# A whole transformer layer on eight cores: expert biases by matmul, smaller casts, earlier x tiles, and attention values kept beside ones

## The chip, the cores and the metric

The kernel runs on the 8 NeuronCores of one Trainium2 chip, one batch element a core, with no traffic between cores. The metric is the device time of the slowest core in microseconds. All rows are of the slowest core of one profiled execution.

## The reference

For each of 8 batch elements x is [2048, 1024]; all arithmetic is fp32.

```python
xn = layernorm(x)
# attention branch, 16 heads of 64
h  = rms_norm(xn) * ln1
q, k = unit(h @ Wq), unit(h @ Wk);  v = h @ Wv      # unit: per head, by 1/sqrt(sum of squares)
a  = softmax(where(causal, (q @ k.T + rel_bias[bucket]) * scale, -1e6))
y  = (a @ v) @ Wo + xn
z  = relu((rms_norm(y) * ln2) @ W1) @ W2 + y        # hidden 4096
# expert branch: gate of 10, top 2; experts 8 and 9 are null
out_e = sum over chosen true experts e of  w_e * (xn @ expert_w[e] + expert_b[e])
return x + z + out_e
```

The first query sees no key, so its row of `a` is even over all keys (the mean of v).

## The kernel before

Each core's program has five queues that are ordered by hand: `sync_prog`, `pool_prog`, `pe_prog`, `dve_prog`, `act_prog` for SyncE, GpSimd, TensorE, VectorE and ScalarE. Each is one straight list of instructions; semaphores join them. Work stands in five stages.

1. Start. 16 tiles of x (128 rows) come in two buffers; moments, the normalized rows (`rows`), transposes (`turn`), the gate. GpSimd issues the casts of Wq, Wk, Wv (fp32 in HBM to bf16) and, four a tile, the 64 casts of the expert weights into scratch memory.
2. Projections: 96 units of 8 matmuls (Q, K, V; 128x512 output), x tiles 4 to 15 woven in. VectorE computes the gate: the places of the chosen rows in slices of 128 rows (`gate_rows`, `gate_places`), then TensorE's 32 small products at unit 95 give the row numbers `idS` with which rows are gathered.
3. Attention: 320 steps, (head pair c, block b of 512 queries, key tile kt). A step is `scores(n+1)` (two products of 64 rows, K^T by Q, beside each other, and the bias products near the diagonal), then some parts of the expert pieces, then `values(n-1)`: four products of 64 columns, v for two heads into bank 4, ones for two heads into bank 5 (the sums). ScalarE makes the exponentials. At the end of each of 32 blocks `block_out` copies both banks into `yd` (L1407), takes the reciprocal, and GpSimd multiplies (`y_mul`). The 138 pieces (46 slices: a transpose piece T and two product pieces O of 8 matmuls each) are spread over the steps by `_spread`. GpSimd gathers rows (`xg_load`), weights and biases of a slice's expert (`wm_load`, `Bm`), and issues the casts of W1 and W2, 1 MB of bf16 each, one every 20 steps.
4. Output product, 16 tiles: TensorE multiplies by Wo; ScalarE makes `xnb` from the x tile `xo`; VectorE adds (`y_out`, L1451: yt) and normalizes (`y_norm`, L1459); GpSimd adds yt into `xo` (L588); SyncE stores it as accscr and loads the next `xo` into one of four buffers.
5. Feed-forward, 4 blocks of 512 rows: 256 matmuls with W1, 256 with W2. GpSimd gathers expert rows (`gr`), VectorE adds them.

The loop on SyncE in stage 4 sets when `xo` tiles come:

```python
for t in range(NTT):
    ...
    e.wait_ge(pool_r, t + 1)
    e.dma_start(acc_d[...], xo[t % 4][:, :]).then_inc(st_r[t % 4], 16)
    if 2 <= t and t + 2 < NTT:
        e.wait_ge(st_r[(t + 2) % 4], 16 * ((t + 2) // 4))
        xo_load(t + 2)
```

Tiles 0 to 3 are loaded ahead of it. VectorE's order is `y_out(t+1)`, `y_norm(t)`; GpSimd's add of tile t waits for `dve_yt` and the load.

Of the kernel before, what the change touches and what calls it, by code (L numbers as in the profile page):

```python
# [118 lines left out]
def _spread():  # L119


    first, behind = 12, 40
# [18 lines left out]
def build_nc():  # L141
# [22 lines left out]
    w2_d = nc.dram_tensor("w2scr", [8, 128, 4 * D], BF16, kind="Internal")  # L164
# [40 lines left out]
    bix = sb("bix", (128, NGR), U32)  # L205
    zero = sb("zero", (128, 8), F32)
    M0 = nc.sbuf_base + 31 & ~31
# [7 lines left out]
    VtL = [at(f"vtl{t}", (128, D), BF16, (32 + 2 * t) * KB) for t in range(NTT)]  # L215
# [9 lines left out]
    xt = [at(f"xt{i}", (128, D), F32, (168 + 4 * i) * KB) for i in range(2)]  # L225
# [4 lines left out]
    GO = [194 * KB]  # L230

# [45 lines left out]
    Pt = [at(f"pt{i}", (128, 512), BF16, (128 + i) * KB) for i in range(8)]  # L277
    yd = [at(f"yd{i}", (128, 1024), F32, (136 + 4 * i) * KB) for i in range(2)]
    vsum = at("vsum", (1, D), F32, 136 * KB)
    Xb = at("xb", (128, H * 256), BF16, 144 * KB)  # L280
    ln2r = at("ln2r", (128, D), F32, 196 * KB)

    Bm = [at(f"bm{i}", (128, D), F32, (120 + 4 * i) * KB) for i in range(2)]
    XG = [at(f"xg{i}", (128, D), BF16, (200 + 2 * i) * KB) for i in range(2)]
# [13 lines left out]
    W1R = at("w1r", (128, 8 * HID), BF16, 80 * KB)  # L298
    W2R = [at(f"w2r{i}", (128, 4 * D), BF16, (32, 40, 48, 56, 144, 152, 64, 72)[i] * KB)
# [7 lines left out]
    ld_x = [sem(f"ld_x{i}") for i in range(2)]  # L307
# [4 lines left out]
    ld_xb = sem("ld_xb")  # L312
# [3 lines left out]
    ld_xg = [sem(f"ld_xg{i}") for i in range(2)]  # L316
    ld_wm = [sem(f"ld_wm{i}") for i in range(2)]
    ld_bm = [sem(f"ld_bm{i}") for i in range(2)]
# [37 lines left out]
    def sync_prog(e):  # L356
        e.dma_start(xt[0][:, :], x_d[0:128, :]).then_inc(ld_x[0], 16)
        e.dma_start(xt[1][:, :], x_d[128:256, :]).then_inc(ld_x[1], 16)
        e.dma_start(gwS[:, :], w_d["gw"][:, :]).then_inc(ld_c, 16)
        e.dma_start(EsS[:, :], w_d["E"][:, :]).then_inc(ld_c, 16)  # L360
        e.wait_ge(pool_set, NPSET)
        e.dma_start(A(yg_d, NROW * D, [[8, 128], [1, 8]]), zero[:, :]).then_inc(st_z, 16)
        for t in range(2, NTT + 2):
# [4 lines left out]
            if t < NTT:  # L368
                e.wait_ge(dve_xn, t - 1)
                e.dma_start(xt[t % 2][:, :], x_d[t * 128:(t + 1) * 128, :]  # L370
                            ).then_inc(ld_x[t % 2], 16)
# [4 lines left out]
            if t == 8:  # L376
# [3 lines left out]
        e.wait_ge(pe_u, 72)  # L380
        e.dma_start(A(Xb, 0, [[H * 256, 128], [256, H], [1, 256]]),
                    A(scr_d, 0, [[1, 128], [CP, H], [1, 256]])).then_inc(ld_xb, 16)
# [22 lines left out]
        e.wait_ge(cv_1, 64)  # L405
        e.wait_ge(cv_2, 128)
        e.wait_ge(pe_qk, NST)
        e.wait_ge(pool_y, 40)
        for i in range(4):
            k = W1_LATE[i]  # L410
            e.dma_start(W1R[:, k * HID:(k + 1) * HID], w1_d[i, :, :]).then_inc(ld_w1b, 16)

# [4 lines left out]
        for t in range(NTT):  # L417
            if t >= 8 and t % 2 == 0:
                w2_load(t // 2 - 4)
# [6 lines left out]
        e.wait_ge(pe_wo, NTT)  # L426
        for i in range(4, 8):
            w2_load(i)
# [21 lines left out]
    NPSET = 22  # L450

    def pool_prog(e):
# [6 lines left out]
        e.memset(epsc[:, 3:4], RMS_EPS * LN_EPS).then_inc(pool_set, 1)  # L459
        e.iota(s2i[:, :], [[1, 2], [0, 64]], channel_multiplier=0, **low).then_inc(pool_set, 1)  # L460
# [16 lines left out]
        e.tensor_scalar(pblk[:, :], iota_p[:, :], 64.0, None, ALU.is_ge).then_inc(pool_set, 1)  # L477
        e.memset(gsm[:, :], 0.0).then_inc(pool_set, 1)
        e.memset(bas[:, :], 0.0).then_inc(pool_set, 1)
        e.wait_ge(ld_c, 16 * NCONST)  # L480
        e.wait_ge(ld_x[0], 16)
        e.wait_ge(ld_x[1], 16)
        for i, nm in enumerate(("Wq", "Wk", "Wv")):
            W, s = (WQ, WK, WV)[i], (ld_wq, ld_wk, ld_wv)[i]
            for k in range(8):
                e.dma_start(W[:, k * D:(k + 1) * D], w_d[nm][k * 128:(k + 1) * 128, :]
                            ).then_inc(s, 16)

        for t in range(NTT):
# [3 lines left out]
            e.tensor_scalar(xr[t % 2][:, :], xt[t % 2][:, :], mv[:, 2 * t:2 * t + 1],  # L493
                            rstd[:, t:t + 1], ALU.subtract, ALU.mult).then_inc(pool_xr, 1)
            for i in range(4 * t, 4 * t + 4):
# [6 lines left out]
        def xg_load(s):  # L502
            if s >= 2:
                e.wait_ge(pe_m, P_T[s - 2] + 1)
            e.indirect_dma_start(XG[s % 2][:, :], None, xn_d[:, :],  # L505
                                 bass.IndirectOffsetOnAxis(ap=idS[:, s:s + 1], axis=0)
                                 ).then_inc(ld_xg[s % 2], 16)

        def wm_load(g):
# [5 lines left out]
            if g >= 2:  # L515
                e.wait_ge(dve_m, P_O[2 * g - 3, 1] + 1)
            e.indirect_dma_start(Bm[g % 2][:, :], None, w_d["eb"][:, :],
                                 bass.IndirectOffsetOnAxis(ap=bix[:, g:g + 1], axis=0)
                                 ).then_inc(ld_bm[g % 2], 16)

        def w1_load(k):
            e.dma_start(W1R[:, k * HID:(k + 1) * HID], w_d["W1"][k * 128:(k + 1) * 128, :]
                        ).then_inc(ld_w1, 16)

        def w1_cast(i):
            k = W1_LATE[i]
            e.dma_start(w1_d[i, :, :], w_d["W1"][k * 128:(k + 1) * 128, :]).then_inc(cv_1, 16)

        def w2_cast(i):
            e.dma_start(A(w2_d, i * 512 * D, [[4 * D, 128], [D, 4], [1, D]]),  # L530
                        A(w_d["W2"], i * 512 * D, [[D, 128], [128 * D, 4], [1, D]])
                        ).then_inc(cv_2, 16)

# [987 lines left out]
```

## Time and profile before

| | us |
|---|---|
| median of 3 runs | 1437.81 (1436.3 to 1441.31) |
| profiled execution, its own time | 1438.07 |
| its span on the slowest core (core 1) | 1436.5 |
| spans of the other cores | 1406.5 to 1431.4 |
| TensorE busy | 1265.5 (88%) |
| ScalarE busy | 646.6 (45%) |
| VectorE busy | 510.4 (36%) |
| GpSimd busy | 334.4 (23%) |
| granted TensorE clock, mean of core 1 | 0.964 |

The busy time of an engine is the union of its instructions; a matmul's duration includes its way through the array, so its cost in a stream is the distance between starts. "Granted clock" is the share of full speed (2.4 GHz) that TensorE had.

### The profile page before, as it was taken

The page shows a single profiled execution, that of the slowest core. Times are in us where ns is not written, and L with a number is a line of the kernel's source. Part 1 is how long each engine was busy: PE and PEld are TensorE (multiplying, and loading weights), DVE is VectorE, ACT ScalarE, POOL GpSimd, SP SyncE. Part 2 cuts the span into 40 slices and gives each one's busy share as a digit, 9 for nine tenths or more (in the row PEclk, how much of TensorE's full clock was granted, in tenths as well). Part 3 has the DMA queues.
Part 4 walks back from the last instruction along what each step waited for, and adds up shares of the span by engine and source line. Part 5 has one row for each costly group of instructions (what it writes and reads, how often), then busy time and mean ns, then how long its engine had stood idle before and what let it go on. Part 6 is the DMA issues. An engine that isn't in the chain of part 4 may idle for free.

```text
span 1436.5 us, 20806 instructions; the slowest of 8 cores (1406.5 to 1436.5 us)
## 1 busy us (share of the span) xinstructions
PE 1265.5 (88%) x7078; PEld 526.4 (37%) x7078; DVE 510.4 (36%) x588; ACT 646.6 (45%) x1172; POOL 334.4 (23%) x334
## 2 busy tenths in 40 slices
PE   1687999968999989988986999678999999999998
PEld 0343444422333333323332333333444444444443
DVE  2345454653444434523443443565112012002002
ACT  1373566526666756654754662565301300300310
POOL 7443433011222322323231220442101001001000
PEclk9999999979999999999998999899999999999999
DMA  8999998026778897898999785767314113213203
GB/s 155 180 139 143 141 150 115 11 80 163 214 197 225 210 230 171 227 204 194 236 193 205 185 178 171 272 241 266 105 53 152 32 44 121 70 43 119 74 30 103
DMA packets 59017, 216.98 MB, mean 151 GB/s; under 512 B 7010, under 2 KB 9114, under 8 KB 53796
## 3 DMA queue, kind: packets, MB, share of 16 engines
q0 software_dynamic: 33728, 131.09, 46.4%
q1 hardware_dynamic: 24804, 84.54, 17.4%
q8 instruction: 62, 1.02, 0.3%
q14 instruction: 39, 0.32, 0.1%
q10 hardware_dynamic: 384, 0.02, 0.0%
HBM read 212.45 MB, written 74.47 MB: 200 GB/s over the span
## 4 chain that ended last, share of the span: by engine, by line
PE 68%; DMA 14%; DVE 7%; issue 6%; ACT 3%; POOL 3%; ACTq 0%; DVEq 0%; SPq 0%; POOLq 0%
PE ps L906 15%; PE ps L889 15%; PE ps L796 9%; DMA xg<-xnscr,idS 7%; PE ps L766 5%; PE ps L691 5%; PE ps L745 5%; PE ps L771 3%; DMA xt<-x 2%; PE ps L753 2%; DMA xo<-x 2%; DVE yd L1407 2%; PE ps L685 2%; PE psh L793 1%; PE ps L634 1%
## 5 line engine op out<-in xcount | busy, mean ns | idle before, releaser
L1019 ACT ACTIVATE pt<-ps,fb 128x512 bf16<-128x512 f32 (+3 forms) x640 | 359.6, 620 | 209.5 <-PE ps L753 109.0
L796 PE MATMUL ps<-wm,xgt 128*128 128x512 bf16 x736 | 210.2, 389 | 17.3 <-DVE og L1425 9.7
L889 PE MATMUL ps<-yn,w1r 128*128 128x512 bf16 x1024 | 223.3, 381 | 0.0
L906 PE MATMUL ps<-w2r,h 128*128 128x512 bf16 x1024 | 221.7, 379 | 0.0
L1074 ACT ACTIVATE h<-ps 128x512 bf16<-128x512 f32 x128 | 76.3, 597 | 308.5 <-PE ps L889 308.5
L1425 DVE TENSOR_TENSOR og<-ps,bm 128x512 f32<-128x512 f32 x92 | 62.3, 678 | 236.8 <-PE ps L796 227.3
L889 PEld LDWEIGHTS ps<-yn,w1r 128*128 128x128 bf16 x1024 | 100.5, 98 | 121.1 <-issue 1.6
L906 PEld LDWEIGHTS ps<-w2r,h 128*128 128x128 bf16 x1024 | 100.2, 98 | 120.9
L766 PE MATMUL ps<-pt,vtl 128*64 128x512 bf16 (+3 forms) x640 | 122.3, 378 | 15.5 <-DVE yd L1407 13.8
L598 POOL DMA_INDIRECT gr<-ygscr,gix x32 | 30.7, 959 | 397.0 <-DVE ro L1477 387.3
L745 PE MATMUL ps<-q,k 64*128 64x512 bf16 (+3 forms) x640 | 117.3, 363 | 5.8 <-DVE idS L1372 3.5
L771 PE MATMUL ps<-pt,ones 128*64 128x512 bf16 (+3 forms) x640 | 115.4, 356 | 0.0
L1477 DVE SCALAR_TENSOR_TENSOR ro<-gr,wk,ro 128x1024 f32<-128x1024 f32 x32 | 41.1, 1285 | 206.8 <-DMA ro<-accscr 116.3
L1412 DVE RECIPROCAL yd<-yd 128x512 f32<-128x512 f32 x32 | 107.3, 3353 | 3.3
L493 POOL TENSOR_SCALAR xr<-xt,mv,rstd 128x1024 bf16<-128x1024 f32 x16 | 65.0, 4060 | 115.3 <-ACT rstd L939 115.2
L796 PEld LDWEIGHTS ps<-wm,xgt 128*128 128x128 bf16 x736 | 60.9, 99 | 80.2 <-issue 53.5
L505 POOL DMA_INDIRECT xg<-xnscr,idS x46 | 45.0, 979 | 168.2 <-PE psh L793 160.8
L766 PEld LDWEIGHTS ps<-pt,vtl 128*64 128x64 bf16 x640 | 36.2, 107 | 126.2 <-issue 120.2
L1485 DVE TENSOR_TENSOR ro<-ps,ro 128x1024 f32<-128x1024 f32 x16 | 19.5, 1220 | 175.5 <-PE ps L906 175.5
L745 PEld LDWEIGHTS ps<-q,k 64*128 64x128 bf16 x640 | 31.0, 93 | 122.4 <-issue 120.0
L512 POOL DMA_INDIRECT wm<-wescr,wix x23 | 22.6, 982 | 202.9 <-PE ps L796 125.7
L685 PE MATMUL ps<-wvS,xT 128*128 128x512 bf16 x256 | 64.5, 399 | 4.9 <-DVE q L1137 4.9
(179 smaller groups left out, 1298.7 us busy)
## 6 DMA issues: line engine op xcount, KB each, us to landing
ygscr<-og SPq DMA_DIRECT2D x46, 512.0 KB
wescr<-ew POOLq DMA_DIRECT2D x64, 256.0 KB, 31.4
xt<-x SPq DMA_DIRECT2D x16, 512.0 KB, 17.3
w2scr<-W POOLq DMA_DIRECT2D x8, 1024.0 KB
xo<-x SPq DMA_DIRECT2D x16, 512.0 KB, 5.7
accscr<-xo SPq DMA_DIRECT2D x16, 512.0 KB, 3.1
w2r<-w2scr SPq DMA_DIRECT2D x8, 1024.0 KB, 8.6
ro<-accscr SPq DMA_DIRECT2D x16, 512.0 KB, 3.2
```

The lines of the kernel that those rows point to most:

```text
L493: e.tensor_scalar(xr[t % 2][:, :], xt[t % 2][:, :], mv[:, 2 * t:2 * t + 1], rstd[:, t:t + 1], ALU.subtract, ALU.mult).then_inc(pool_xr, 1)
L685: m = e.matmul(bank[:, 0:512], X[:, k * 512 + (c // 2) * 128:k * 512 + (c // 2 + 1) * 128], WV[:, k * D + (c % 2) * 512:k * D + (c % 2 + 1 ...
L691: m = e.matmul(bank[:, 0:512], W[:, k * D + c * 128:k * D + (c + 1) * 128], X[:, k * 512:(k + 1) * 512], start=(k == 0), stop=(k == 7))
L745: m = e.matmul(pb[2 * (n % 2) + j][:, q0:512], K16[c][64 * j:64 * j + 64, kt * 128:(kt + 1) * 128], Q16[c][64 * j:64 * j + 64, b * 512 + q ...
L766: e.matmul(pb[4][64 * j:64 * j + 64, q0:512], VtL[kt][:, c * 128 + 64 * j:c * 128 + 64 * j + 64], Pt[(2 * n + j) % 8][:, q0:512], start=(k ...
L771: m = e.matmul(pb[5][64 * j:64 * j + 64, q0:512], ones[:, 0:64], Pt[(2 * n + j) % 8][:, q0:512], start=(kt == 0), stop=(kt == 4 * b + 3))
L796: m = e.matmul(pb[6 + i % 2][:, 0:512], XGT[s % 2][:, k * 128:(k + 1) * 128], Wm[s // 2 % 2][:, k * D + hf * 512:k * D + (hf + 1) * 512], ...
L889: i = e.matmul(pb[FB[j % 4]][:, 0:512], W1R[:, k * HID + j * 128:k * HID + (j + 1) * 128], YN16[:, k * T + b * 512:k * T + (b + 1) * 512], ...
L906: i = e.matmul(pb[4 + (u % 2) * 2 + hf][:, 0:512], H16[hk][:, o * 128:(o + 1) * 128], W2R[hk // 4][:, hk % 4 * D + hf * 512:hk % 4 * D + ( ...
L1019: e.activation(Pt[u % 8][:, q0:512], pb[2 * (n % 2) + j][:, q0:512], AF.Exp, bias=fb[:, h:h + 1]).then_inc(act_exp, 1)
L1074: e.activation(H16[j][:, :], pb[FB[j % 4]][:, 0:512], AF.Relu).then_inc(act_h, 1)
L1412: e.reciprocal(yd[p][:, 512:1024], yd[p][:, 512:1024]).then_inc(dve_rc, 1)
```

## The change

Several edits in one:

- Values: v is held as `Vt`; GpSimd copies, per head pair, v of head 0, 64 columns of ones (written once) and v of head 1 side by side into `Va`. `values` then makes one product of 128 columns per head: [v0 | 1] into bank 4, [1 | v1] into bank 5. `block_out` copies four quarters (64 partitions by 512), so that values and sums stand as before. Exponentials have 6 buffers instead of 8.
- Expert biases: no gather of biases and no add in the pieces (`og` is a plain copy). The weights of a row's two experts, split in high and low bf16 parts, are laid out as `cwp` (24 columns a tile), transposed to `CWT`, and multiplied with the split biases `EBt` in the output product's stage (`biases(t)`, into banks 4 and 5). VectorE adds the result into `xo` (`y_biases`), and GpSimd's add waits for that.
- The output product uses two pairs of banks instead of three.
- The gate's 32 products of places move from unit 95 into step 5 of attention, with the second `gate_places` behind the last unit; pieces start at step 16 instead of 12.
- x tiles 2 and 3 are loaded at once (four buffers at first); Wq's casts go ahead of GpSimd's setup and none of the weights waits for the constants; the expert weights' casts start with tile 4.
- Casts of W1, W2 and Wo are of 256 KB, one every five steps; the second half of W2 is no longer cast to scratch but loaded from W2 at the end of the output product's stage.
- Three buffers for gathered rows instead of two; the bias bands `Xb` of a head pair are loaded pair by pair.
- The first four `xo` tiles are loaded two slices earlier; the wait for the last expert stores moves from ScalarE's first `y_xn` to VectorE's `y_out(1)`.

The core of the diff:

```diff
@@ sync_prog
+        x_load(0)
+        x_load(1)
...
+        x_load(2)
+        x_load(3)
...
-            if i == P_O[NSL - 1, 0]:
+            if i == P_O[NSL - 3, 1]:
                 for t in range(4):
                     xo_load(t)
...
         for t in range(NTT):
-            if t >= 8 and t % 2 == 0:
-                w2_load(t // 2 - 4)
             e.wait_ge(pool_r, t + 1)
@@ pool_prog
-            for i in range(4 * t, 4 * t + 4):
+            for i in range(max(0, t - 4) * 16 // 3, max(0, t - 3) * 16 // 3):
...
+        def va_copy(c, g):
+            e.tensor_copy(A(Va, g * 768, [[NTT * 192, 128], [192, 4], [128, 2], [1, 64]]),
+                          A(Vt, g * 4 * D + c * 128, [[NTT * D, 128], [D, 4], [64, 2], [1, 64]])
+                          ).then_inc(pool_va, 1)
...
+            c, r = n // SPP, n % SPP
+            if c < 7 and r in (30, 34, 38):
+                e.wait_ge(pe_pv, n - 2)
+                va_copy(c + 1, (r - 30) // 4)
+            if c >= 1 and r == 2:
+                e.wait_ge(pe_pv, n - 2)
+                va_copy(c, 3)
...
-            if n % 20 == 10:
...
+            if n % 5 == 0:
...
         for t in range(NTT):
             e.wait_ge(dve_yt, t + 1)
-            e.wait_ge(ld_xo[t % 4], 16 * (t // 4 + 1))
-            e.wait_ge(act_xn, t + 1)
+            e.wait_ge(dve_xb, t + 1)
             e.tensor_tensor(xo[t % 4][:, :], xo[t % 4][:, :], yt[t % 2][:, :], ALU.add
                             ).then_inc(pool_r, 1)
+
+        e.wait_ge(pe_b, NTT)
+        for i in range(4, 8):
+            w2_load(i)
@@ pe_prog
+            if kt % 4 == 0:
+                e.wait_ge(pool_va, 4 * c + kt // 4 + 1)
             if kt == 0 and n:
-                e.wait_ge(dve_yc, 4 * c + b)
+                e.wait_ge(dve_yc, 4 * (4 * c + b))
...
             for j in range(2):
-                e.matmul(pb[4][64 * j:64 * j + 64, q0:512],
-                         VtL[kt][:, c * 128 + 64 * j:c * 128 + 64 * j + 64],
-                         Pt[(2 * n + j) % 8][:, q0:512],
-                         start=(kt == 0), stop=(kt == 4 * b + 3))
-            for j in range(2):
-                m = e.matmul(pb[5][64 * j:64 * j + 64, q0:512], ones[:, 0:64],
-                             Pt[(2 * n + j) % 8][:, q0:512],
+                m = e.matmul(pb[4 + j][:, q0:512],
+                             Va[:, kt * 192 + 64 * j:kt * 192 + 64 * j + 128],
+                             Pt[(2 * n + j) % 6][:, q0:512],
                              start=(kt == 0), stop=(kt == 4 * b + 3))
...
+            if n == 5:
+                places()
+            if n in (6, 7):
+                weights_turn(n - 6)
...
+        def biases(t):
+
+            if t >= 1:
+                e.wait_ge(dve_xb, t)
+            for hf in range(2):
+                i = e.matmul(pb[4 + hf][:, 0:512], CWT[:, t * 128:(t + 1) * 128],
+                             EBt[:, hf * 512:(hf + 1) * 512], start=True, stop=True)
+            i.then_inc(pe_b, 1)
@@ dve_prog
-            e.tensor_copy(yd[p][:, :], ps[:, 2048:3072]).then_inc(dve_yc, 1)
-            e.wait_ge(dve_yc, n + 1)
+            for j in range(2):
+                r, z = slice(64 * j, 64 * j + 64), slice(64 - 64 * j, 128 - 64 * j)
+                e.tensor_copy(yd[p][r, 0:512], pb[4 + j][r, 0:512]).then_inc(dve_yc, 1)
+                e.tensor_copy(yd[p][r, 512:1024], pb[4 + j][z, 0:512]).then_inc(dve_yc, 1)
+            e.wait_ge(dve_yc, 4 * (n + 1))
...
+            if t == 1:
+                e.wait_ge(st_yg[0], 16 * ((NSL + 1) // 2))
+                e.wait_ge(st_yg[1], 16 * (NSL // 2))
...
+        def y_biases(t):
+            e.wait_ge(pe_b, t + 1)
+            e.wait_ge(act_xn, t + 1)
+            e.wait_ge(ld_xo[t % 4], 16 * (t // 4 + 1))
+            e.tensor_tensor(xo[t % 4][:, :], ps[:, 2048:3072], xo[t % 4][:, :], ALU.add
+                            ).then_inc(dve_xb, 1)
+
         e.wait_ge(ld_ln2, 16)
         y_out(0)
         for t in range(NTT):
             if t + 1 < NTT:
                 y_out(t + 1)
             y_norm(t)
+            y_biases(t)
```

## Rows read from the trace of the kernel before

**Rows 1.** Windows of core 1: PE, PEld, DVE, ACT, POOL busy; granted clock; DMA share; GB/s.

```profile
250.00:310.00 60.00, 45.94 (x216) 20.60 (x214) 41.22 (x106) 27.54 (x46) 0.00 (x0) 0.84 0.05 10
310.00:891.00 581.00, 519.46 (x3370) 181.69 (x3369) 238.04 (x219) 359.59 (x640) 147.57 (x156) 0.96 0.84 200
891.00:991.00 100.00, 73.59 (x390) 35.07 (x388) 61.56 (x33) 57.72 (x96) 43.39 (x17) 0.91 0.74 256
```

**Rows 2.** Timeline of TensorE, one step of attention: start us, us, what, idle before.

```profile
566.44 0.82 PE L796 MATMUL ps<-wm,xgt 128*128 128x512 bf16 x3
567.19 0.41 PE L766 MATMUL ps<-pt,vtl 128*64 128x512 bf16 x2
567.43 0.38 PE L771 MATMUL ps<-pt,ones 128*64 128x512 bf16 x2
567.74 0.39 PE L745 MATMUL ps<-q,k 64*128 64x512 bf16 x2
568.07 0.39 PE L796 MATMUL ps<-wm,xgt 128*128 128x512 bf16 x1
```

**Rows 3.** Waits of TensorE from 303 to 891 us: total us, times, longest.

```profile
PE psh L793 <- DMA xg<-xnscr,idS: 25.2, 5, 12.0
PE ps L766 <- DVE yd L1407: 13.8, 26, 1.2
```

**Rows 4.** Timeline of the output product's stage, its tiles' chain.

```profile
913.99 1.23 DVE L1451 TENSOR_TENSOR yt<-ps,xnb 128x1024 f32<-128x1024 f32 x1 [3.64 <-PE ps L863]
...
927.72 3.14 POOL L588 TENSOR_TENSOR xo<-xo,yt 128x1024 f32<-128x1024 f32 x1 [2.68 <-DVE yt L1451]
...
933.27 1.28 DVE L1459 SCALAR_TENSOR_TENSOR y<-yt,r2c,ln2r 128x1024 bf16<-128x1024 f32 x1
...
936.10 1.24 ACT L1027 ACTIVATE xnb<-xo,nmr,rstd 128x1024 f32<-128x1024 f32 x1 [2.37 <-DMA xo<-x]
...
939.14 2.34 POOL L588 TENSOR_TENSOR xo<-xo,yt 128x1024 f32<-128x1024 f32 x1 [2.38 <-DVE yt L1451]
939.23 3.33 DVE L1459 SCALAR_TENSOR_TENSOR y<-yt,r2c,ln2r 128x1024 bf16<-128x1024 f32 x1 [0.36 <-ACT r2c L1041]
...
948.93 1.24 ACT L1027 ACTIVATE xnb<-xo,nmr,rstd 128x1024 f32<-128x1024 f32 x1 [3.44 <-DMA xo<-x]
```

**Rows 5.** Timeline of VectorE in the first 40 us.

```profile
17.76 1.19 DVE L1115 TENSOR_TENSOR xT<-xf,ln1c 128x1024 bf16<-128x1024 f32 x1
37.68 1.29 DVE L1097 BATCH_NORM_STATS2 bst<-xt 128x6 f32<-128x512 f32 x2 [18.73 <-DMA xt<-x]
```

**Rows 6.** Timeline of TensorE, the first projection.

```profile
57.88 5.71 PE L691 MATMUL ps<-xT,wqS 128*128 128x512 bf16 x16
```

**Rows 7.** Timeline of TensorE, last projections and first scores.

```profile
296.43 3.57 PE L685 MATMUL ps<-wvS,xT 128*128 128x512 bf16 x8 [4.89 <-DVE q L1137]
303.14 2.61 PE L720 MATMUL ps<-rA,rB 128*128 128x92 bf16 x32 [3.14 <-DVE rB L1290]
...
309.70 0.61 PE L745 MATMUL ps<-q,k 64*128 64x512 bf16 x2 [3.52 <-DVE idS L1372]
```

**Rows 8.** Weight loads of the attention loop by form: busy us, mean ns.

```profile
L796 PEld LDWEIGHTS ps<-wm,xgt 128*128 128x128 bf16 x736 | 60.9, 99 | 80.2 <-issue 53.5
...
L766 PEld LDWEIGHTS ps<-pt,vtl 128*64 128x64 bf16 x640 | 36.2, 107 | 126.2 <-issue 120.2
```

**Rows 9.** Timeline of VectorE at a block's end.

```profile
559.24 1.23 DVE L1407 COPY yd<-ps 128x1024 f32<-128x1024 f32 x1 [2.20 <-PE ps L771]
```

**Rows 10.** Timeline of VectorE, a copy of one partition.

```profile
317.54 0.68 DVE L1396 COPY vsum<-ps 1x512 f32<-1x512 f32 x1 [6.06 <-PE ps L810]
```

**Rows 11.** Timeline of TensorE behind two idle stretches.

```profile
667.89 0.59 PE L796 MATMUL ps<-wm,xgt 128*128 128x512 bf16 x2 [2.22 <-DVE og L1425]
...
785.37 0.64 PE L766 MATMUL ps<-pt,vtl 128*64 128x512 bf16 x2 [0.15 <-DVE yd L1407]
```

**Rows 12.** Timeline of TensorE, start of the unbroken feed-forward part.

```profile
991.22 6.69 PE L889 MATMUL ps<-yn,w1r 128*128 128x512 bf16 x24
```

More of the change, by code:

```diff
@@ L119, in _spread @@
 def _spread():
-    first, behind = 12, 40
+    first, behind = 16, 40
     room = [0.4 + 1.66 * (512 - first_query(b, kt)) / 1000 if n >= first else 0.0
@@ L306, in build_nc @@
     ld_c = sem("ld_c")
-    ld_x = [sem(f"ld_x{i}") for i in range(2)]
+    ld_x = [sem(f"ld_x{i}") for i in range(4)]
     st_xr = [sem(f"st_xr{i}") for i in range(2)]
@@ L311, in build_nc @@
     ld_fb = sem("ld_fb")
-    ld_xb = sem("ld_xb")
+    ld_xb = [sem(f"ld_xb{i}") for i in range(2)]
+    pool_one, pool_va = sem("pool_one"), sem("pool_va")
     ld_wq, ld_wk, ld_wv = sem("ld_wq"), sem("ld_wk"), sem("ld_wv")
@@ L425, in sync_prog @@
                 xo_load(t + 2)
-        e.wait_ge(pe_wo, NTT)
-        for i in range(4, 8):
+        for i in range(4):
             w2_load(i)
@@ L540, in pool_prog @@
         e.wait_ge(dve_id, 2)
-        for s in range(2):
+        for s in range(3):
             xg_load(s)
@@ L814, in mean, with places, weights_turn @@
                 m.then_inc(pe_vs, 1)
-        e.wait_ge(dve_id, 2)
+        def places():
+            e.wait_ge(dve_g, NG)
+            e.wait_ge(dve_vs, 2)
+            for t in range(2 * NTT):
+                m = e.matmul(pb[7][:, 0:2 * NSL],
+                             rB[t // NTT][:, t % NTT * 128:(t % NTT + 1) * 128],
+                             rA[t // NTT][:, t % NTT * 2 * NSL:(t % NTT + 1) * 2 * NSL],
+                             start=(t == 0), stop=(t == 2 * NTT - 1))
+            m.then_inc(pe_id, 1)
+        def weights_turn(hf):
+            e.wait_ge(dve_w, 7)
+            if hf == 0:
+                e.wait_ge(dve_vs, 3)
+            else:
+                e.wait_ge(dve_id, 2)
+            for t in range(8 * hf, 8 * hf + 8):
+                o = (6 + hf) * 1024 + t % 8 * 128
+                m = e.transpose(psh[0:24, o:o + 128], cwp[:, t * 24:(t + 1) * 24], iden_b[:, :])
+            m.then_inc(pe_cw, 1)
         scores(0)
@@ L871, in pe_prog @@
                 yn_tr(t - 2)
+            if t == 1:
+                e.wait_ge(dve_yc, 128)
+            if t >= 1:
+                biases(t - 1)
+        biases(NTT - 1)
         for b in range(4):
@@ L1113, in cols @@
                 e.wait_ge(pe_u, 24 * (b - 1))
+            if t == 4:
+                e.wait_ge(pool_xr, 4)
             e.wait_ge(act_xf, 2 * (t + 1))
```

305 lines of the change are left out of this document (177 added, 128 removed).

## The prediction

> **What bounds the kernel now.** I read the busy times by stage first. The attention loop, 310 to 891 us, holds 581 us with TensorE busy for 519 of them; the stage of the output product behind it, 100 us, has TensorE busy for 74, VectorE for 62, and nothing full [rows 1]. Then the timeline of TensorE for one step of attention: it runs from one operation into the next, 1.63 us a step (566.44 to 568.07), while ScalarE is busy for only 360 of the 581 us; TensorE is the bound there, and what each change of kind costs it can be read from the starts [rows 2]. The waits of TensorE say where it is not fed: 25.2 us for gathered rows in five waits, 13.8 us for the copy that ends a block [rows 3]. Last the timeline of the output product's stage. There the chain is no engine but a round trip: GpSimd finishes a tile of xo, SyncE stores it and loads the tile two further on, ScalarE makes xnb of it, VectorE adds it (yt), GpSimd adds again. From 927.72 to 939.14 us, that is 11.4 us, and it brings two tiles forward, since even and odd tiles run beside each other [rows 4].
>
> **Start: x tiles 2 and 3 at once, weights not behind the constants.** VectorE ends its setup with cols(0) at 18.95 us and then idles 18.73 us for tile 2 [rows 5]; the first projection starts at 57.88 us, 20.2 us behind that tile's statistics [rows 6]. With the tile there, its statistics start at about 21 us (2 us allowed for more transfers in flight), so the projections start at 41: minus 17. The transfers of the expert weights, now begun with tile 4, do the same work in less time. They are hidden by the projection stage, behind whose transfers some 60 us are free: from 250 to 310 us the DMA engines are busy for 0.05 [rows 1]. If a later x tile comes late instead, the gain shrinks: bounds 0 and minus 20.
>
> **The gate's placing moves into attention.** Now it stands ahead of the first scores: waits of 4.89, 3.14 and 3.52 us and 2.61 us of products [rows 7], 14.2 in all, of which about 13 go (VectorE still has the last evacuations). Back comes, in steps 4 to 7: the products, 2.6 us, 16 turns of the bias weights, about 1 us, and some 3 us because mean's copies now stand on VectorE behind the placing of the second choice, the weights' parts and the biases' split: plus 7. The third gather buffer and the start of the pieces at step 16 instead of 12 cover the later idS. Bounds: minus 13 and plus 3 for the two together; I take minus 6.
>
> **Values beside ones.** Today two products of 64 columns run beside each other: both value products take 0.24 us start to start, both products with ones 0.31 with the switch behind them [rows 2]. A full product takes 0.75/3, less the switch: 0.217. So four half products cost 0.43 us of streaming and two whole ones cost the same 0.43. The halved count saves no streaming. What goes is a switch of tile form: three products of the experts need 0.65 us but the values start 0.75 behind them, so 0.10; and 0.02 between the pairs. Scores, of 64 rows, keep their own two switches (0.33 - 0.22 = 0.11 each). 0.12 us for 320 steps is minus 38, if TensorE stays the bound; 0 if the switch stays.
> The weight loads bear on this: 107 ns for 64 columns, 99 for 128 [rows 8], so the wider load costs nothing more. The Trainium skill, "TensorE: Matmul & The Clock Gate", section "LDWEIGHTS (loading the stationary operand)", speaks against the change: the time of a load goes by its columns. By it the load doubles and, where it lies bare, 2 x 0.05 us a step turn the minus 38 into about minus 5; the row says otherwise, and I go by the row.
>
> **A block's end.** One copy of 1024 columns took 1.23 us [rows 9]. Now there are four copies of 64 partitions by 512, and a copy of 512 columns of a single partition took 0.68 [rows 10]: the time goes by columns, not by partitions. Four end to end are 2.7, a little less where neighbours overlap: plus 1.3 us. The next block's first values wait for all four. That wait already exists in 26 of 31 cases (0.5 us on average [rows 3]), so there is hardly slack: 31 x 1.3, less 4 for the five with slack, is plus 36. Behind it nothing more is late: the reciprocal and the pieces on VectorE shift with TensorE. Bounds: 0 and plus 46. The last block's copies also stand ahead of the last pieces: plus 2.
>
> **Smaller casts, third buffer, no bias gathers.** The gathers that TensorE waited for stood behind 1 MB casts on GpSimd's queue; with casts of 256 KB and one buffer more I take the 25.2 us as gone [rows 3]. After the 12.0 us wait a pair took 0.64 instead of 0.41 us [rows 11, 2], half clock; the stage's granted clock is 0.96 [rows 1], so 0.04 x 581 = 23 us are lost to it, and I give back a third, 8. Minus 33; bounds minus 10 and minus 48. The 23 gathers of biases were off the path. Copying v beside ones (32 copies on GpSimd) has ten steps of lead and is free; if it were late, TensorE would wait for it at a head pair's first step.
>
> **The output product's stage.** The biases are now added there: two products a tile and, on VectorE, y_biases (PSUM and xo into xo), about 1.23 us, the form of yt's add [rows 4]. The products are covered by TensorE's idle time. The add is not. VectorE's order is y_out(t+1), y_norm(t), y_biases(t). GpSimd's add of tile t now waits for y_biases(t), and the load of tile t+2 still waits for GpSimd's add of t. But y_out(t+2), next on VectorE, needs that load. So y_norm(t+1) and y_biases(t+1) are queued behind a whole round trip: the two interleaved chains become one, and each tile pays the round trip alone. From y_biases to y_biases [rows 4]: to GpSimd 0.26 (938.88 to 939.14), its add 2.34, its end to xnb 5.24 (930.86 to 936.10, store, load and landing), xnb's start to y_norm's start 3.13 (936.10 to 939.23), y_norm 1.28 as in the row at 933.27, y_biases 1.23, less 0.1 of overlap: 13.4 us.
> y_norm takes 1.28 us when it starts first and 3.33 when GpSimd's add is running [rows 4]. In the new order GpSimd's add falls into VectorE's idle time, so I take 1.28. The Trainium skill, "SBUF — State Buffer", section "SBUF: two separate sides", says that GpSimd and a VectorE operation with two SBUF inputs lock the same pair of ports for the whole instruction; by it, if the two met each time, the cycle would be 15.5 and the stage 25 us longer.
> Loads 4 to 15 wait in this way, 12 cycles. The third tile's y_biases ends near 917.6 (yt at 913.99, 1.23, 1.28, 1.23; the wait for the last expert store ahead of it only moves from ScalarE to VectorE). 917.6 + 12 x 13.4 = 1078; there the last biases are released and the feed-forward starts. Now it runs unbroken from 991.22 [rows 12], with 16 of its products (3.6 us) done before. 1078 + 3.6 - 991 is plus 91. Landing: the slow row is 941.48 to 948.93, 7.45 us, beside loads of W2 which the change moves away; at that, plus 117. At 4.8, the fastest, plus 85.
> The casts of W2's second half straight into place start behind the stage and are needed some 60 us later; they are covered.
>
> **Sum.** -17 - 6 - 38 + 36 + 2 - 33 + 91 = +35. The profiled execution took 1438.1 us (span 1436.5), the median of the runs is 1437.8, so I need no correction: 1473 us.
>
> **Rivals.** (1) The forecast, the loss in the last stage outweighs all gains: 0.73, its own range 1445 to 1500. (2) The waits at block ends, now about 1.8 us, cost clock too. After 2.22 us idle two products still took 0.59, full speed [rows 11], which speaks against it; some waits will pass 2.3, though. If each costs 1.5 us more, plus 46: 1519; 0.12. (3) On the other side: the four copies are hidden, because a step's scores and pieces last as long as they do. That takes 36 off and brings 1437, and the clock's other 15 us with them 1422; against it stands that the wait exists already in 26 blocks. It is faster once the cycle in the last stage is below 11 us or the earlier gains pass 91; 0.10, two thirds of it faster. (4) The change of order does not bind, and the last stage stays at two tiles a round trip: 1382; only if a load did not have to wait for its predecessor's add, against the waits in the code: 0.05.
> The range leaves (4), the low part of (3) and the high part of (2) outside: 1434 to 1510. A measurement tells 0.3%, 4.3 us. Faster 0.12, within 0.03, slower 0.85.
>
> **What would show it.** In the profile after: the stage of the output product takes about 190 us instead of 100, xnb waits for xo once a tile with some 8 us or more between, y_out follows y_biases with a gap of 9 us; yt's adds stand 13.4 us apart. A full step of attention with three pieces takes 1.51 us. Values wait for the block's copies in nearly all 31 blocks with 1.8 us each; no wait for gathered rows above 2 us. First projection near 41 us. The prediction is wrong if y_biases is found ahead of the next tile's wait, if the landing takes under 3 us, or if steps of attention shrink by more than 0.25 us.

## The result and the profile after

The changed kernel takes 1523.9 us, median of four runs (1522.9 to 1526.7), against 1439.6 us of the kernel before on the same chip: a ratio of 1.059, 95% interval 1.056 to 1.062. It is slower by 84 us where 35 were forecast (1473 us), and it lies above the range of 1434 to 1510. The direction was right, the size was not. Ratios here and below leave out executions in which the cores of one die show a lower clock and the time is some per cent longer; the medians of the experiments hold every run.

The two profiled executions (spans 1436.5 and 1523.0 us) split the difference by three marks on TensorE: first scores, first product of the output stage, first product of the feed-forward part.

| stretch | before | after | difference | forecast |
|---|---|---|---|---|
| start to first scores | 309.7 | 283.9 | -25.8 | -30 |
| attention | 581.0 | 609.3 | +28.3 | -26 |
| output product's stage | 93.6 | 180.5 | +86.9 | +91 |
| the rest | 452.2 | 449.3 | -2.9 | 0 |

Three stretches came within 5 us of their forecasts. Attention missed by 54.

The windows of core 0 of the changed kernel answer to [rows 1]: busy PE, PEld, DVE, ACT, POOL, then granted clock, DMA share, GB/s.

```profile
250.00:284.00 34.00, 26.86 (x116) 11.55 (x116) 23.99 (x66) 17.95 (x30) 0.29 (x1) 0.87 0.10 19
284.00:893.00 609.00, 504.66 (x2723) 195.76 (x2776) 299.69 (x337) 357.88 (x640) 168.93 (x203) 0.91 0.65 169
893.00:1074.00 181.00, 103.29 (x394) 41.07 (x401) 57.47 (x48) 57.13 (x94) 34.02 (x15) 0.72 0.31 102
```

Attention has 609 us with TensorE busy for 505: the stage is no longer full, and its granted clock fell from 0.96 to 0.91 (0.92 to 0.94 between 310 and 820 us on the seven other cores). The stage behind it has every engine idle for more than 40% of the time. What TensorE waits for (total us, times, longest), over the whole span; it answers to [rows 3]:

```profile
PE ps L827 <- DVE yd L1519: 68.4, 31, 4.5
PE psh L929 <- DVE y L1587: 62.7, 13, 8.4
...
PE ps L853 <- DVE og L1535: 16.9, 10, 3.2
```

(og and xgt are VectorE's copies out of PSUM in the expert pieces: of the products and of the transposed rows.)

No wait for gathered rows is left, and the wait for the copies at a block's end grew from 13.8 us to 68.4, in all 31 blocks. The timeline of one such end, VectorE and the value products of TensorE; it answers to [rows 9] and [rows 11]:

```profile
582.94 0.68 DVE L1518 COPY yd<-ps 64x512 f32<-64x512 f32 x1 [2.50 <-PE ps L827]
...
583.65 0.69 DVE L1519 COPY yd<-ps 64x512 f32<-64x512 f32 x1
584.38 0.69 DVE L1518 COPY yd<-ps 64x512 f32<-64x512 f32 x1
585.10 0.68 DVE L1519 COPY yd<-ps 64x512 f32<-64x512 f32 x1
585.89 3.35 DVE L1524 RECIPROCAL yd<-yd 128x512 f32<-128x512 f32 x1
...
585.93 1.01 PE L827 MATMUL ps<-pt,va 128*128 128x512 bf16 x2 [2.08 <-DVE yd L1519]
...
587.71 0.84 PE L827 MATMUL ps<-pt,va 128*128 128x384 bf16 x2
```

The copies start 0.71 to 0.73 us apart and do not overlap; the last ends 2.84 us after the first began, against 1.23 before. TensorE stands idle for 2.08 us, and then two products of 512 columns take 1.01 us, where a full step has 0.59:

```profile
570.65 0.59 PE L827 MATMUL ps<-pt,va 128*128 128x512 bf16 x2
571.18 0.39 PE L801 MATMUL ps<-q,k 64*128 64x512 bf16 x2
571.50 0.82 PE L853 MATMUL ps<-wm,xgt 128*128 128x512 bf16 x3
572.16 0.59 PE L827 MATMUL ps<-pt,va 128*128 128x512 bf16 x2
```

That step takes 1.51 us (570.65 to 572.16), as forecast, against 1.63 in [rows 2].

Last, one tile's round trip in the output product's stage, which answers to [rows 4]:

```profile
941.76 1.22 DVE L1594 TENSOR_TENSOR xo<-ps,xo 128x1024 f32<-128x1024 f32 x1
...
943.12 2.34 POOL L649 TENSOR_TENSOR xo<-xo,yt 128x1024 f32<-128x1024 f32 x1 [10.53 <-DVE xo L1594]
...
950.32 1.24 ACT L1122 ACTIVATE xnb<-xo,nmr,rstd 128x1024 f32<-128x1024 f32 x1 [9.03 <-DMA xo<-x]
...
951.87 1.22 DVE L1579 TENSOR_TENSOR yt<-ps,xnb 128x1024 f32<-128x1024 f32 x1 [8.89 <-ACT xnb L1122]
...
953.45 1.29 DVE L1587 SCALAR_TENSOR_TENSOR y<-yt,r2c,ln2r 128x1024 bf16<-128x1024 f32 x1 [0.36 <-ACT r2c L1136]
954.65 1.22 DVE L1594 TENSOR_TENSOR xo<-ps,xo 128x1024 f32<-128x1024 f32 x1
```

From one y_biases to the next it is 12.89 us, and it brings one tile forward. VectorE idles for 8.89 us ahead of yt, with y_biases of the older tile behind it in its queue.

### The profile page after: what moved, and what is told of

Read it like the earlier page. It is cut to its first block, busy times and chain, and to the rows that moved or that the text cites. A ratio compares the mean times of both kernels' runs of the same rounds, so it can differ in the third digit from the quotient of the medians.

```text
span 1523.0 us, 19889 instructions; the slowest of 8 cores (1512.1 to 1523.0 us)
## 1 busy us (share of the span) xinstructions
PE 1275.2 (84%) x6361; PEld 545.7 (36%) x6486; DVE 565.3 (37%) x711; ACT 645.4 (42%) x1172; POOL 358.4 (24%) x390
## 4 chain that ended last, share of the span: by engine, by line
PE 67%; DVE 12%; issue 8%; DMA 5%; ACT 4%; POOL 2%; another core or an unknown queue 1%; DVEq 0%; ACTq 0%; SPq 0%; POOLq 0%
PE ps L984 15%; PE ps L1002 14%; PE ps L853 11%; PE ps L827 8%; PE ps L801 6%; PE ps L756 5%; DMA xo<-x 3%; DVE yd L1519 3%; DVE yd L1518 3%; PE ps L809 3%; POOL xo L649 2%; PE ps L750 1%; PE psh L850 1%; DVE xo L1594 1%; PE ps L699 1%
## 5 line engine op out<-in xcount | busy, mean ns | idle before, releaser
L827 PE MATMUL ps<-pt,va 128*128 128x512 bf16 (+3 forms) x621 | 179.8, 371 | 71.3 <-DVE yd L1519 68.4
L853 PE MATMUL ps<-wm,xgt 128*128 128x512 bf16 x702 | 214.4, 407 | 24.7 <-DVE og L1535 16.9
L1535 DVE COPY og<-ps 128x512 f32<-128x512 f32 x92 | 62.2, 677 | 233.7 <-PE ps L853 222.0
L801 PE MATMUL ps<-q,k 64*128 64x512 bf16 (+3 forms) x640 | 121.3, 376 | 6.5 <-DVE vt L1227 3.3
L827 PEld LDWEIGHTS ps<-pt,va 128*128 128x128 bf16 x640 | 59.5, 101 | 136.5 <-issue 92.7
L953 PE MATMUL ps<-wo_r,q 128*128 128x512 bf16 x248 | 76.3, 477 | 2.0 <-issue 2.0
L1122 ACT ACTIVATE xnb<-xo,nmr,rstd 128x1024 f32<-128x1024 f32 x16 | 19.7, 1239 | 129.6 <-DMA xo<-x 113.3
L649 POOL TENSOR_TENSOR xo<-xo,yt 128x1024 f32<-128x1024 f32 x16 | 37.5, 2341 | 155.7 <-DVE xo L1594 155.7
```

The source lines that it names most:

```text
L649: e.tensor_tensor(xo[t % 4][:, :], xo[t % 4][:, :], yt[t % 2][:, :], ALU.add).then_inc(pool_r, 1)
L801: m = e.matmul(pb[2 * (n % 2) + j][:, q0:512], K16[c][64 * j:64 * j + 64, kt * 128:(kt + 1) * 128], Q16[c][64 * j:64 * j + 64, b * 512 + q ...
L827: m = e.matmul(pb[4 + j][:, q0:512], Va[:, kt * 192 + 64 * j:kt * 192 + 64 * j + 128], Pt[(2 * n + j) % 6][:, q0:512], start=(kt == 0), st ...
L853: m = e.matmul(pb[6 + i % 2][:, 0:512], XGT[s % 2][:, k * 128:(k + 1) * 128], Wm[s // 2 % 2][:, k * D + hf * 512:k * D + (hf + 1) * 512], ...
L953: i = e.matmul(pb[(t % 2) * 2 + hf][:, 0:512], Q16[k][:, t * 128:(t + 1) * 128], WoR[:, k * D + hf * 512:k * D + (hf + 1) * 512], start=(k ...
```

## The experiments

Ten kernels ran; every ratio is against the kernel before on the same chip. "Attention" is again first scores to first output product. The first four ran on one chip, the next four on a second, the last two on a third. Across these groups two ratios compare better than two times.

**One copy at the block's end.** The changed kernel with one copy; it leaves out the move of the sums to the values' partitions, so its result is not the layer's:

```diff
-            for j in range(2):
-                e.tensor_copy(yd[p][r, 0:512], pb[4 + j][r, 0:512]).then_inc(dve_yc, 1)
-                e.tensor_copy(yd[p][r, 512:1024], pb[4 + j][z, 0:512]).then_inc(dve_yc, 1)
+            e.tensor_copy(yd[p][:, :], ps[:, 2048:3072]).then_inc(dve_yc, 1)
...
```

> The changed kernel with one copy of 1024 columns at a block's end again instead of four of 512 (the sums are then not moved to the values' partitions, so the output product works on wrong factors; the move alone is left out). Theory 1, the four copies cost what attention lost: the waits of values for the block's copies fall from 68 to about 15 us, and with them the clock of the attention loop rises from 0.91 to 0.95 or more; 1524 - 54 - 20 = about 1450. Rival 2, the whole-array products pull the clock down or are slow themselves: the waits go, the clock stays near 0.91, about 1470. Rival 3, the waits only uncover another one behind them (the pieces' evacuation): 1490 or more.

Measured: 1453.3 us, ratio 1.012 (1.009 to 1.016). Attention 534.4 us (287.66 to 822.06), 74.9 less than in the changed kernel. Its value products (line, form, count, busy, mean ns, idle ahead):

```profile
L827 PE MATMUL ps<-pt,va 128*128 128x512 bf16 (+3 forms) x640 | 175.0, 356 | 14.9 <-DVE yd L1516 13.6 <-issue 0.7 <-ACT pt L1114 0.5
```

The windows of 310 to 820 us, of this kernel and then of the changed one (columns as above):

```profile
310.00:820.00 510.00, 463.29 (x2645) 183.09 (x2646) 230.92 (x208) 348.90 (x624) 164.26 (x198) 0.97 0.79 195
```

```profile
310.00:820.00 510.00, 425.18 (x2288) 164.38 (x2330) 247.02 (x265) 312.61 (x560) 153.27 (x188) 0.91 0.69 175
```

The waits for the block's copy are 13.6 us against 68.4. So 55 of the 75 us are the waits themselves. The other 20 are in the products: TensorE's busy time in attention is 484.6 us against 504.9, the mean of L827 is 356 ns against 371, and the granted clock is 0.97 against 0.91. The whole-array products are in both kernels, so the rival by which they lower the clock falls.

**The same with the old value products.** On top of the last one:

```diff
             for j in range(2):
-                m = e.matmul(pb[4 + j][:, q0:512],
-                             Va[:, kt * 192 + 64 * j:kt * 192 + 64 * j + 128],
+                e.matmul(pb[4][64 * j:64 * j + 64, q0:512],
+                         Vt[:, kt * D + c * 128 + 64 * j:kt * D + c * 128 + 64 * j + 64],
+                         Pt[(2 * n + j) % 6][:, q0:512],
+                         start=(kt == 0), stop=(kt == 4 * b + 3))
+            for j in range(2):
+                m = e.matmul(pb[5][64 * j:64 * j + 64, q0:512], ones[:, 0:64],
...
```

> The changed kernel with the old products too: four of 64 columns and one copy, everything else as changed (the copies of v beside ones stay, unused by the products). It says what the whole products bring alone, as the difference to the kernel with one copy and whole products. Theory (a switch of tile form of 0.10 to 0.12 us a step goes): 35 to 40 us slower than e1, about 1488. Rival (the gain of a step is eaten by ScalarE or by waits elsewhere): within 10 us of e1. Rival 2 (whole products lower the clock): faster than e1.

Measured: 1484.0 us, ratio 1.034 (1.031 to 1.038); attention 566.2 us (287.71 to 853.88). Whole products are worth 31.8 us here, 0.10 us a step, against 0.12 forecast, and the total differs by 31 us where 35 to 40 were expected. The wait for the block's copy is the same (13.9 us) and so is the clock (0.97 from 310 to 820 us), so the difference lies in the products. What is left against the kernel before, 566.2 to 581.0, is 15 us, and it belongs to the other edits: 25.2 us of waits for gathered rows went, but those for og and xgt together rose from 17.7 to 23.4 us.

**Four copies in the kernel before.** The other way round, the suspected cost alone put into the kernel before:

```diff
-            e.tensor_copy(yd[p][:, :], ps[:, 2048:3072]).then_inc(dve_yc, 1)
+            for j in range(2):
+                r = slice(64 * j, 64 * j + 64)
+                e.tensor_copy(yd[p][r, 0:512], pb[4][r, 0:512]).then_inc(dve_yc, 1)
+                e.tensor_copy(yd[p][r, 512:1024], pb[5][r, 0:512]).then_inc(dve_yc, 1)
```

> The kernel before with its one copy of a block's end cut into four of 64 partitions by 512 columns (no partition shift, same data), nothing else changed. Theory 1: each takes 0.68 to 0.72, so values wait 1.6 us more for 31 blocks, 50 us, plus 10 to 25 of clock: 1500 to 1515. Rival (the cost comes from the move across partitions or from the other edits): 1440 to 1480.

Measured: 1488.9 us, ratio 1.038 (1.033 to 1.042), 51 us more than before. That lies between the two ranges, 11 us under the theory's and 9 above the rival's. Its waits, over the whole span:

```profile
PE ps L766 <- DVE yd L1410: 58.5, 31, 2.5
```

Attention 628.5 us (308.42 to 936.88), 47.5 more, although 11 us of waits for gathered rows went (13.9 are left of 25.2). The four copies cost in both kernels, then: the prediction's rival by which they are hidden falls, and so does most of the rival by which the cost is the move across partitions, since nothing moves here. They cost less in this kernel: its wait is 1.9 us a block against 2.2.

**The biases in another order.** The changed kernel with y_biases right behind y_out, and the bias products behind their own tile's product:

```diff
...
         y_out(0)
+        y_biases(0)
         for t in range(NTT):
             if t + 1 < NTT:
                 y_out(t + 1)
+                y_biases(t + 1)
             y_norm(t)
-            y_biases(t)
```

> The changed kernel with y_biases(t) on VectorE right behind y_out(t) and biases(t) on TensorE right behind the tile's product, nothing left out. Theory (the round trip of xo is paid per tile because y_biases is queued behind the next y_out): two tiles share a round trip of about 12.9 us again, the output product's stage falls from 180 to about 108 us, the total to about 1450. Rival (the added work on VectorE and the bank pairs bound the stage, not the order): 1490 to 1524.

Measured: 1437.6 us, ratio 1.000 (0.998 to 1.002): 86 us from the order alone. The edit moves the biases on VectorE and on TensorE together; what each of the two is worth was not measured. The stage takes 95.0 us instead of 180.5, 13 less than expected. GpSimd's adds of xo in it, and the y_norm ahead of the first:

```profile
923.20 1.28 DVE L1585 SCALAR_TENSOR_TENSOR y<-yt,r2c,ln2r 128x1024 bf16<-128x1024 f32 x1
923.43 3.27 POOL L649 TENSOR_TENSOR xo<-xo,yt 128x1024 f32<-128x1024 f32 x1 [7.92 <-DVE xo L1592]
...
927.18 3.25 POOL L649 TENSOR_TENSOR xo<-xo,yt 128x1024 f32<-128x1024 f32 x1 [0.49 <-DVE xo L1592]
...
935.78 3.26 POOL L649 TENSOR_TENSOR xo<-xo,yt 128x1024 f32<-128x1024 f32 x1 [5.35 <-DVE xo L1592]
```

Two of them stand in one round trip of 12.35 us (923.43 to 935.78), as in the kernel before. Attention stays nearly as slow as in the changed kernel (604.1 us).

**Two engines at the block's end.** The reordered kernel, and ScalarE takes the two copies of values while VectorE takes the two of sums:

```diff
+        def values_out(n):
+            e.wait_ge(pe_pv, LASTB[n] + 1)
...
+            for j in range(2):
+                r = slice(64 * j, 64 * j + 64)
+                e.copy(yd[n % 2][r, 0:512], pb[4 + j][r, 0:512]).then_inc(act_cp, 1)
```

> The changed kernel with the biases of the output products in the order of the run before (1437.6 us there), and at a block's end VectorE and ScalarE make two 64-partition copies each at the same time: ScalarE the values, VectorE the sums. Theory 1 (the block's end costs what the release of the banks takes, plus the clock that the wait costs): the banks are free 2 x 0.7 = 1.4 us after the last product instead of 2.85, so the waits of 66 us fall to 15 to 30, and with 10 to 20 of clock the kernel runs about 1380, range 1370 to 1400; attention 545 to 560 us instead of 601. Rival (the two engines hold each other up at the same banks, or ScalarE's two copies hold up the exps behind them, so that the loss only moves): copies longer than 0.9 us or waits of the values for exps above 30 us, and a time of 1410 to 1440.

Measured: 1379.9 us, ratio 0.962 (0.957 to 0.966), 58 us below the kernel with the order alone (55 by the ratios). Attention 546.5 us. The block's end, both engines and TensorE:

```profile
559.67 1.18 ACT L1113 COPY yd<-ps 64x512 f32<-64x512 f32 x2 [0.73 <-PE ps L830]
...
559.70 1.41 DVE L1533 COPY yd<-ps 64x512 f32<-64x512 f32 x2 [2.50 <-PE ps L830]
...
561.36 0.59 PE L830 MATMUL ps<-pt,va 128*128 128x512 bf16 x2 [0.75 <-DVE yd L1533]
```

TensorE waits 0.75 us and its products are at full speed behind it. The waits are 21.2 us in 25 blocks, the clock from 310 to 820 us is 0.97. The waits for exps came to 13.3 us, below the 30 of the rival.

**One raw copy, then three inside SBUF.** The reordered kernel, with two gather buffers, the third's place being used for `sm`:

```diff
+            e.tensor_copy(yd[p][:, :], ps[:, 2048:3072]).then_inc(dve_yc, 1)
...
+            e.tensor_copy(sm[0:64, :], yd[p][64:128, 0:512]).then_inc(dve_sh, 1)
+            e.tensor_copy(sm[64:128, :], yd[p][0:64, 512:1024]).then_inc(dve_sh, 1)
+            e.wait_ge(dve_sh, 3 * n + 2)
+            e.tensor_copy(yd[p][64:128, 0:512], yd[p][64:128, 512:1024]).then_inc(dve_sh, 1)
```

> The same order of biases; at a block's end one 128x1024 copy takes everything out of the banks, and three 64-partition copies inside SBUF then put sums and values on the right partitions. The buffer that this needs is taken from the third gather buffer, so two are left, as in the kernel before. Theory 1 (only the release counts, and VectorE has room for 2 us more in a block of 18): waits for the copy of about 14 us as in the run with one copy, attention about 534 us, and a kernel of 1453 - 86 = 1367 if the smaller casts alone had taken away the waits for gathered tiles, up to 1392 if those 25 us come back with two buffers. Rival (VectorE's 2 us more come ahead of the gather copies og and xgt, and their waits grow): waits for og and xgt of 45 us and more where the run with one copy had 25, and 1400 to 1430.

Measured: 1419.0 us, ratio 0.986 (0.983 to 0.990). The theory missed by 27 to 52 us and the rival's range holds the time:

```profile
PE ps L855 <- DVE og L1539: 39.1, 14, 5.3
...
PE ps L829 <- DVE yd L1516: 16.4, 28, 2.0
PE ps L855 <- DVE xgt L1534: 14.4, 7, 4.8
...
PE psh L852 <- DVE og L1539: 7.5, 5, 2.5
```

The banks come free early (16.4 us of waits), but VectorE's next expert copy is late. The timeline of VectorE shows why:

```profile
580.36 1.23 DVE L1516 COPY yd<-ps 128x1024 f32<-128x1024 f32 x1 [2.50 <-PE ps L829]
581.76 0.42 DVE L1520 COPY sm<-yd 64x512 f32<-64x512 f32 x1 [0.17 <-DVE yd L1516]
582.21 0.42 DVE L1521 COPY sm<-yd 64x512 f32<-64x512 f32 x1
582.74 0.42 DVE L1523 COPY yd<-yd 64x512 f32<-64x512 f32 x1
583.26 3.35 DVE L1528 RECIPROCAL sm<-sm 128x512 f32<-128x512 f32 x1
586.53 0.63 DVE L1539 COPY og<-ps 128x512 f32<-128x512 f32 x1
```

In the changed kernel 3.4 us lie between the banks' release and the start of the next og (585.78 to 589.16); here 4.9 (581.59 to 586.53). Counted from the start of the first copy, og is as late in both, 6.2 us. So the earlier release took waits at the banks away and part of them came back as waits for og and xgt: 61.0 us here, 22.7 in the changed kernel. VectorE has idle time enough in a block, but not there. The run settles another point: with two gather buffers only 1.0 us of waits for gathered rows came back, so it is not the third buffer that took the 25 us away. The smaller casts are the likely cause, but the 23 gathers of biases left GpSimd's queue in the same edit, and no run separates the two.

**Constants ahead of the casts.** The kernel with the order alone, and

```diff
-        w_load(WQ, "Wq", ld_wq)
...
+        e.wait_ge(ld_c, 16 * NCONST)
+        e.wait_ge(ld_x[0], 16)
+        e.wait_ge(ld_x[1], 16)
+        w_load(WQ, "Wq", ld_wq)
         w_load(WK, "Wk", ld_wk)
```

> The reordered kernel (1437.6 us) with one more thing undone: the casting transfers of Wq and Wk are issued after constants and the first two x tiles have landed, as in the kernel before, not at once. If they are what put the first products back (constants landed after 16 us instead of 8), the first projection starts at 40 to 43 us instead of 49 and the kernel takes 1429 to 1432. If the early casts win as much at the projections as they lose at the first tile, it stays at 1436 to 1439.

Measured: 1430.3 us, ratio 0.993 (0.989 to 0.997). TensorE's first product and the first projection, in the changed kernel and then in this one:

```profile
16.08 0.99 PE L684 MATMUL ps<-iden_f,gwS 10*128 10x10 f32 x8 [16.08 <-DMA gbB<-gb]
...
49.23 3.19 PE L756 MATMUL ps<-xT,wqS 128*128 128x512 bf16 x7 [0.22 <-issue]
```

```profile
12.05 1.00 PE L687 MATMUL ps<-iden_f,gwS 10*128 10x10 f32 x8 [12.05 <-DMA gbB<-gb]
...
43.55 5.60 PE L759 MATMUL ps<-xT,wqS 128*128 128x512 bf16 x16
```

The time is in the expected range. The first projection starts 5.7 us earlier than in the changed kernel, and 7.8 earlier than in the kernel with the order alone (51.31).

**Both.** Shared copies and constants first.

> Both: shared copies at the block's end and constants ahead of the casts. The two lie in different stages and should add: 7 us below the run with the shared copies, about 1373 if that is at 1380, or the same as it if constants first brings nothing.

Measured: 1373.6 us, ratio 0.955 (0.951 to 0.959), 6 us below shared copies alone, with overlapping intervals. The two add as expected; attention 546.2 us as without the start's edit.

**The reciprocal behind the expert copies.** The sixth run said that VectorE's work right behind the release counts. So in this kernel the reciprocal is cut in two, each half behind the next copy of an expert piece:

```diff
             while done < P_AT[n]:
                 piece_out(done)
                 done += 1
+                if late:
+                    late.pop(0)()
```

(`late` holds the two halves that the block's end left; what remains of it goes ahead of the next block's end.)

> The kernel with shared copies and constants first (1373.6 us), and the reciprocal of the sums cut into two halves of 256 columns, each put behind the next copy of an expert piece, not ahead of all of them. Theory (what holds TensorE up after a block's end is VectorE's work between the release and the next expert copy, here 3.35 us of reciprocal): the waits for og and xgt fall from 20.5 us to under 8, and the kernel takes 1355 to 1362. Rival (those waits come from the expert pieces' own spacing, or a half of 1.7 us stands in the way as often as the whole): og and xgt stay at 16 us or more and the time at 1370 to 1376.

Measured: 1355.5 us, ratio 0.938 (0.933 to 0.943), where the eighth run had 0.955 (0.951 to 0.959). The expert products' group, with what TensorE waited for ahead of them, and the windows of 310 to 820 us:

```profile
L859 PE MATMUL ps<-wm,xgt 128*128 128x512 bf16 x702 | 200.7, 385 | 8.6 <-DVE xgt L1553 3.6 <-DVE og L1558 2.2 <-issue 1.6
```

```profile
310.00:820.00 510.00, 465.30 (x2656) 188.45 (x2707) 244.81 (x279) 390.10 (x698) 166.96 (x200) 0.99 0.85 201
```

The waits for og and xgt are 5.8 us against 20.9, attention 521.8 us against 546.2, of which 15 are those waits, and the clock is 0.99. This kernel beats both: 6% below the one before.

**The same for the raw copy.** The three copies inside SBUF and the halves one by one behind the expert copies.

> The kernel with one whole copy at the block's end and three copies inside SBUF (1419 us), and these three and the two halves of the reciprocal put one by one behind the next copies of expert pieces. Theory (there VectorE's 1.4 + 3.35 us behind the release made the 61 us of waits for og and xgt): they fall below 20 us, the clock in attention comes back from 0.93 to 0.97, and the kernel takes 1365 to 1380. Rival (the extra copies are too much for VectorE wherever they stand): og and xgt stay above 40 us and the time above 1400.

Measured: 1377.0 us, ratio 0.955 (0.950 to 0.960), 42 us less from the place of work alone (45 by the ratios). On the profiled core the waits for og and xgt are 16.0 us, 13.1 of them ahead of expert products, and the clock from 310 to 820 us is 0.96. But 13.9 us of waits for gathered rows are back on this core and 5.6 to 14.0 on the seven others: at this pace two gather buffers no longer do.

## Why the prediction was wrong

**The failed step is "A block's end".** It was put at plus 36 and 2 more for the last block. The runs show 74.9 us (the first against the changed kernel): 55 of waits and 20 of slower products. Two parts of the working failed.
- The size of the wait. The four copies were put at 2.7 us, "a little less where neighbours overlap", which left 1.8 us of wait a block. They do not overlap, they start 0.72 us apart, and the banks are free after 2.84 us; the wait is 2.2 us. The forecast was 31 x 1.3 = 40 us less 4 for slack; the release came 1.6 us later, 31 x 1.6 = 50, and the waits grew by 55, from 13.6 to 68.4. So no slack helped in the changed kernel, while in the kernel before the same four copies brought 45 (58.5 for 13.8). Whether the shorter step makes this difference was not tested; on the seven other cores the changed kernel's waits are 64 to 66 us.
- The clock. It was put at nothing, because a pair of products behind 2.22 us of idle time was at full speed [rows 11]. That was one row. After 9 of the 31 waits of the changed kernel the next pair of products takes 1.01 us and not 0.59, after four more a product or a pair is partly slow (0.58 to 0.63 us for one, 0.92 for a pair), and after the others it is at full speed; waits of 1.95 to 2.3 us stand in both groups, so the length of the wait alone does not decide it. The stage's clock is 0.91. This is the mechanism of rival 2, which had a chance of 0.12 and was priced at 46 us; it gave 20.

**"Smaller casts, third buffer" gave about half.** Forecast: minus 33 here and plus 7 for the placing, minus 26 together; the second run gives minus 15. The waits for gathered rows went as forecast (25.2 us to none). But with them gone the waits for og and xgt grew by 5.7 us, to the next wait in line, and the clock from 310 to 820 us, 0.96 in the kernel before, was 0.97 in the second run: the 8 us put down for it can at most be there in part. That the third buffer was not needed for it, the sixth run shows at that run's pace; at the pace of the tenth, two buffers are too few. Neither casts and bias gathers nor casts and placing were measured apart.

**"Values beside ones" was right in kind, 6 us too large.** Minus 31.8 for minus 38. The full step has the forecast length, 1.51 us; where the 6 us are missing was not read. The Trainium skill, "TensorE: Matmul & The Clock Gate", section "LDWEIGHTS (loading the stationary operand)", makes a wider load dearer; the prediction's estimate from it was a gain of about 5 us. The loads of 128 columns took 101 ns in this loop after the change, those of 64 took 107 before [rows 8], and the gain came: the measurement speaks against that reading here. The working also counted only that a load gets wider; a step has two such loads in place of four, so by the same rule its loads would take as long in sum as before.

**"The output product's stage" was right.** A cycle of 12.96 us (the mean of ten, bias products at 943.12 to 1072.76) for 13.4, a stage longer by 86.9 for 91. The order explains it, since moving the biases alone brings the stage back to 95.0 us from 180.5, where it was 93.6. Most of the 0.44 us a cycle lies in the landing: 4.86 us from GpSimd's end to xnb in the tile shown, where 5.24 were taken. y_norm took 1.28 us in the new order, as taken there, with GpSimd's add in VectorE's idle time; in the fourth run's order GpSimd's add meets VectorE's work and takes 3.26 us instead of 2.34, while y_norm, 0.23 us ahead of it (923.20 and 923.43), keeps its 1.28. The Trainium skill, "SBUF — State Buffer", section "SBUF: two separate sides", says that of the two the one that starts first keeps the shared ports for its whole instruction while the other waits. The trace agrees: here the add starts second and is the longer one, and before the change it was y_norm, at 939.23 behind an add at 939.14 [rows 4].

**The start gave 8.6 of 17.** The first projection began at 49.23 us and not at 41 [rows 6]. The working allowed 2 us for more transfers in flight; the constants landed 7.6 us later (16.08 against 8.47 us at TensorE's first product). Casts of the weights ahead of them are a good part of the cause: with the constants first the first product is at 12.05, 4.0 of the 7.6 us, and the first projection at 43.55, 5.7 of the 8.2 us by which it was late. The rest may be x tiles 2 and 3 in flight, which no run tested. The stretch behind made up for half: from first projection to first scores 17.1 us went, where 13 were forecast for the placing.

So the sum: attention missed by 54 us, of which 37 are the block's end, 11 the casts and the placing, and 6 the products; the start's miss of 4 and the last stage's of 4 cancel. The range failed because the two bounds that mattered, plus 46 for the block's end and 46 for the clock, were kept in separate cases: the waits came out above the first, and a part of the second came with them. One bound of the third rival was also miscounted: 12 cycles of 11 us give back 29 of the 35 us, so the kernel would have been faster only below 10.5.

## What to carry to other kernels

When an edit lengthens what stands between the last product and the release of a PSUM bank, count the release and not the engine's share of time, and expect the price to be more than the wait: here 55 us of waits brought 20 us of slower products. The same engine's work right behind the release counts as well, if the matmul engine needs that engine next; moving a reciprocal behind two short copies was worth 25 us by the two ratios (18 by the times, which are from two chips). Where two chains are interleaved in one queue, ask of each operation that is added whether it stands ahead of or behind the next wait: their order was worth 86 us.

## What the runs showed of the hardware

- A copy of 64 partitions by 512 columns from PSUM took 0.69 us, and a pair of them starts 0.72 us apart. The copy of 128 by 1024 took 1.23, and one of a single partition by 512 took 0.68 [rows 10]. In these rows the time goes with the columns, not the partitions, so cutting the copy into four of half the height took 2.84 us in place of 1.23. Inside SBUF the same 64 by 512 took 0.42 us.
- ScalarE and VectorE read the same two banks at once, on different partitions: pairs of 1.18 and 1.41 us starting 0.03 us apart. VectorE's pair took as long as it does alone (0.69 each, 0.72 apart); ScalarE alone was not measured.
- The reciprocal took 3.35 us for 512 columns and 1.74 for 256, far more than a copy of that size.
- TensorE's granted clock between 310 and 820 us was lower where TensorE waited more. With waits at block ends and for expert copies of 68 and 23 us it was 0.91, with 66 and 23 (the kernel with the order alone) 0.93, with 16 and 61 also 0.93, with 14 to 24 and 20 to 26 it was 0.97, with 20 and 6 it was 0.99. After a wait of some 2 us the products behind it were sometimes at full and sometimes at half speed.
